# A transformer layer on one core: weight words moved to GpSimd, probability sums parted, and the passage into attention rearranged

## The diff under test

- The parted sums: the four float32 products of a step, 512 columns each, become two sets of four of 256 columns. The first set stays where the whole was; the second comes after the step's last shifted tile.
- The words: GpSimd issues the loads of the packed words and narrows them to 8 bits (before: SyncE's queue and ACT). The 14 items are spread over three chunks in place of two (5, 5 and 4), with three buffers for two.
- The waits on the last stores of q, k and v go from the end of the first stage to SyncE's and GpSimd's programs in attention.
- An exponential of four columns at the end of ACT's first stage brings its table load there.
- PE multiplies eight idle products of 512 columns at the end of the first stage.
- Two lead tiles move from the ninth and tenth output of the last chunk to its second and sixth, and the split of the first unit's maxima with them.
- The scale of the output weights is worked out later: `largest(3)` after the eighth output of chunk 1 (before: the fourth), `spread_max(3)` in chunk 2 (before: chunk 1).

```diff
...
@@ -73,6 +73,10 @@
 GU_ITEMS = 2 * KT
 D_PAIRS = -(-FT // 2)
 WORDS = GU_ITEMS + D_PAIRS
+PARTS_STORES = 16 * (1 + CH * QKM // 4)
+V_STORES = 16 * (1 + TT // 2)
+WBUF = 3
+WORD_SLOTS = [(c, m) for c in (1, 2) for m in (0, 2, 3, 5, 7)] + [(3, m) for m in (0, 2, 4, 6)]
 
 
 def load_qk(eng, t, qk_dram, m, g, b, par):
@@ -105,12 +109,17 @@
 
 def word_loads(e):
 
-    return 16 * sum(max(1, len(word_tiles(i))) for i in range(e % 2, e + 1, 2))
+    return 16 * sum(max(1, len(word_tiles(i))) for i in range(e % WBUF, e + 1, WBUF))
+
+
+def word_item(c, m):
+
+    return WORD_SLOTS.index((c, m)) if (c, m) in WORD_SLOTS else None
 
 
 def lead_tiles(m):
 
-    first, end = (2 * n + max(0, min(n - QKM, 2)) for n in (m, m + 1))
+    first, end = (2 * n + (n > 1) + (n > 5) for n in (m, m + 1))
     return range(first, end)
 
 def max_scores(nc, pe, t, n0, g0, r, halves=range(S // BANK)):
...
@@ -276,25 +285,10 @@
             sp.dma_start(xin[:, 1], x_tiles[:, TPC:2 * TPC, :]).then_inc(x_loaded[1], 16)
             sp.dma_start(wo32[:, :, :], wo.rearrange("(k p) n -> p k n", p=P)).then_inc(wo_loaded, 16)
 
-            def load_words(e):
-                if e >= 2:
-                    sp.wait_ge(nibbles_ready, e - 1)
-                if e < GU_ITEMS:
-                    pieces = [(P, qw_gu[e // 2 * P // PACK:(e // 2 + 1) * P // PACK, e % 2 * INTER:(e % 2 + 1) * INTER], slice(0, INTER))]
-                else:
-                    pieces = [(rows_of(f), qw_d[f * P // PACK:(f * P + rows_of(f)) // PACK, :], slice(i * H, (i + 1) * H))
-                              for i, f in enumerate(word_tiles(e))]
-                for rows, src, cols in pieces:
-                    sp.dma_start(words[0:rows, e % 2, cols], src.unsqueeze(1).broadcast_to([rows // PACK, PACK, cols.stop - cols.start]))\
-                        .then_inc(words_loaded[e % 2], 16)
-
             def stores(c, last=False):
                 for m in range(QKM):
                     sp.wait_ge(lo_ready, c * QKM + m + 3)
                     sp.dma_start(qk_out[m, :, :, ds(c * BANK, BANK)], parts[:, m % 4]).then_inc(parts_stored[m % 4], 16)
-                    e = (c - 1) * QKM + m + 2
-                    if 0 <= e < WORDS:
-                        load_words(e)
                 for j in range(TPC):
                     sp.wait_ge(v_ready, c * TPC + j + 5)
                     sp.dma_start(v_out[:, ds(c * TPC + j, 1), :, :].rearrange("p n g e -> p (n g) e"),
@@ -324,10 +318,6 @@
                 load_v(sp, t, v_dram, 0, g, 0, g)
                 stores(c, c == CH - 1)
             sp.wait_ge(tables_stored, 64)
-            for s in range(4):
-                sp.wait_ge(parts_stored[s], 16 * (1 + CH * QKM // 4))
-            for s in range(2):
-                sp.wait_ge(v_stored[s], 16 * (1 + TT // 2))
 
         @block.gpsimd
         def _(pool):
@@ -354,12 +344,39 @@
                 pool.wait_ge(hi_ready, n + 1)
                 nc.gpsimd.tensor_tensor(parts[:, m % 4, 1], qk32[:, m % 2], parts[:, m % 4, 0], ALU.subtract).then_inc(lo_ready, 1)
 
+            def load_words(e):
+                if e < GU_ITEMS:
+                    pieces = [(P, qw_gu[e // 2 * P // PACK:(e // 2 + 1) * P // PACK, e % 2 * INTER:(e % 2 + 1) * INTER], slice(0, INTER))]
+                else:
+                    pieces = [(rows_of(f), qw_d[f * P // PACK:(f * P + rows_of(f)) // PACK, :], slice(i * H, (i + 1) * H))
+                              for i, f in enumerate(word_tiles(e))]
+                for rows, src, cols in pieces:
+                    pool.dma_start(words[0:rows, e % WBUF, cols], src.unsqueeze(1).broadcast_to([rows // PACK, PACK, cols.stop - cols.start]))\
+                        .then_inc(words_loaded[e % WBUF], 16)
+
+            def nibbles(e):
+                pool.wait_ge(unpacked, e + 1)
+                if e < GU_ITEMS:
+                    to, src = t["nib_gu"][:, e, :], words[:, e % WBUF, :]
+                else:
+                    f, n = word_tiles(e)[0], len(word_tiles(e))
+                    rows = rows_of(f)
+                    to, src = t["nib_d"][0:rows, f:f + n, :].rearrange("p f n -> p (f n)"), words[0:rows, e % WBUF, 0:n * H]
+                nc.gpsimd.tensor_copy(to, src).then_inc(nibbles_ready, 1)
+                if e + WBUF < WORDS:
+                    pool.wait_ge(nibbles_ready, e + 1)
+                    load_words(e + WBUF)
+
             pool.sem_inc(lo_ready, 2)
             for m in range(QKM):
                 qk_rest(0, m)
+                if m >= QKM - WBUF:
+                    load_words(m - (QKM - WBUF))
             for c in range(1, CH):
                 for m in range(QKM):
                     qk_rest(c, m)
+                    if word_item(c, m) is not None:
+                        nibbles(word_item(c, m))
 
             pool.wait_ge(scales_ready, 4)
             for k in range(KT):
@@ -400,16 +417,6 @@
 
             w_high(0)
             act.wait_ge(bias_ready, 1)
-
-            def nibbles(e):
-                act.wait_ge(unpacked, e + 1)
-                if e < GU_ITEMS:
-                    to, src = t["nib_gu"][:, e, :], words[:, e % 2, :]
-                else:
-                    f, n = word_tiles(e)[0], len(word_tiles(e))
-                    rows = rows_of(f)
-                    to, src = t["nib_d"][0:rows, f:f + n, :].rearrange("p f n -> p (f n)"), words[0:rows, e % 2, 0:n * H]
-                nc.scalar.activation(to, src.bitcast(I32), ACT.Copy).then_inc(nibbles_ready, 1)
 
             def chunk(c, first=False, last=False):
                 more = not last
@@ -428,9 +435,6 @@
                                          scale=sc[:, back:back + 1]).then_inc(hi_ready, 1)
                     if m in (1, 4) and first:
                         w_high(1 + m // 4)
-                    e = (c - 1) * QKM + m
-                    if 0 <= e < WORDS:
-                        nibbles(e)
                 if more:
                     for i in range(TPC):
                         x_high(c + 1, i)
@@ -439,6 +443,7 @@
             for c in range(1, CH - 1):
                 chunk(c)
             chunk(CH - 1, last=True)
+            nc.scalar.activation(exp_ready[:, :], std[:, :], ACT.Exp)
             for k in range(KT):
                 act.wait_ge(wo_scaled, k + 1)
                 nc.scalar.activation(wo16[:, 0, k], wo32[:, k, :], ACT.Copy).then_inc(wohi_ready, 1)
@@ -557,8 +562,8 @@
             def unpack(e):
                 rows = P if e < WORDS - 1 else FL
                 cols = INTER if e < GU_ITEMS else len(word_tiles(e)) * H
-                v.wait_ge(words_loaded[e % 2], word_loads(e))
-                nc.vector.tensor_scalar(words[0:rows, e % 2, 0:cols], words[0:rows, e % 2, 0:cols], t["shift"][0:rows, 0:1], 15,
+                v.wait_ge(words_loaded[e % WBUF], word_loads(e))
+                nc.vector.tensor_scalar(words[0:rows, e % WBUF, 0:cols], words[0:rows, e % WBUF, 0:cols], t["shift"][0:rows, 0:1], 15,
                                         ALU.logical_shift_right, ALU.bitwise_and).then_inc(unpacked, 1)
 
             w_low(0)
@@ -635,9 +640,10 @@
                     if not more:
                         for r in lead_tiles(m):
                             maximum(nc, v, t, 0, r)
-                    e = (c - 1) * QKM + m
-                    if 0 <= e < WORDS:
-                        unpack(e)
+                            if r == PASS:
+                                split_max(nc, v, t, 0, 0)
+                    if word_item(c, m) is not None:
+                        unpack(word_item(c, m))
                     if c == 0 and m == 0:
                         other_scales()
                     if c == 0 and m == 2:
@@ -647,7 +653,7 @@
                     if c == 1 and m == 1:
                         v.wait_ge(wo_loaded, 16)
                         magnitude(MO, wo32[:, :, :].rearrange("p k n -> p (k n)"))
-                    if c == 1 and m == 3:
+                    if c == 1 and m == 7:
                         largest(3)
                     if m == (1 if c == 0 else 2) and more:
                         moments(c + 1)
@@ -657,7 +663,7 @@
                         table_rows()
                     if c == 1 and m == 2:
                         unpack_zeros()
-                    if c == 1 and m == 5:
+                    if c == 2 and m == 5:
                         out_scales()
                 for j in range(TPC):
                     if c == 0:
@@ -669,8 +675,6 @@
                     if not more:
                         for r in lead_tiles(QKM + j):
                             maximum(nc, v, t, 0, r)
-                            if r == PASS:
-                                split_max(nc, v, t, 0, 0)
 
         @block.tensor
         def _(pe):
@@ -758,8 +762,10 @@
                             pe.wait_ge(xlo_ready, c * TPC + TPC + 2)
                         for k in range(KT):
                             product(c, m, wp, xp, k)
-                    if c == 1 and m in (2, 4):
```

(49 more changed lines are left out.)

## What the kernel has to compute

```python
def _layernorm(x, axis=-1, eps=1e-05):
    m = jnp.mean(x, axis=axis, keepdims=True)
    v = jnp.var(x, axis=axis, keepdims=True)
    return (x - m) / jnp.sqrt(v + eps)
...
    def _L0_attn_ref(x, attn_qkvw, attn_qkvb, attn_ow, attn_ob):
        ...
        qkv = x @ attn_qkvw + attn_qkvb
        ...
        scores = jnp.einsum('bhqd,bhkd->bhqk', q, k) * scale
        probs = jax.nn.softmax(scores, axis=-1)
        ctx = jnp.einsum('bhqk,bhkd->bhqd', probs, v)
        ctx = jnp.transpose(ctx, (0, 2, 1, 3)).reshape(B, S, H)
        return ctx @ attn_ow + attn_ob
    def _L0_ffn_ref(x, qweight_gu, qzeros_gu, scales_gu, g_idx_gu, qweight_down, qzeros_down, scales_down, g_idx_down):
        ...
        w_gu = _dequant(qweight_gu, qzeros_gu, scales_gu, g_idx_gu)
        inter = jnp.einsum('bsh,hf->bsf', x, w_gu)
        gate, up = (inter[..., :INTER], inter[..., INTER:])
        h = jax.nn.silu(gate) * up
        w_d = _dequant(qweight_down, qzeros_down, scales_down, g_idx_down)
        return jnp.einsum('bsf,fh->bsh', h, w_d)
    x = L0_attn_x
    xn = _layernorm(x, axis=-1)
    x = x + _L0_attn_ref(xn, ...) + _L0_ffn_ref(xn, ...)
```

## Where the time went without the edit

| | value |
|---|---|
| median of 3 runs | 1221.15 us |
| the profiled execution | 1224.29 us, its span 1222.5 us |
| granted TensorE clock, mean | 0.982 |
| PE busy | 1170.4 us (96%) |
| DVE busy | 812.5 us (66%) |
| ACT busy | 715.6 us (59%) |
| POOL busy | 277.7 us (23%) |
| maxima of scores on DVE, 512 tiles | 603.0 us busy, 1219 ns each |
| exponentials on ACT, 1024 tiles | 528.6 us busy |
| sums on PE, 2048 matmul records of 512 columns | 273.5 us busy, 601 ns each |
| idle of DVE before the maxima | 35.6 us, of it 31.6 for PE's scores |
| idle of ACT before the exponentials | 70.0 us |

### Its profile

The page is one execution under the profiler, slowest core; times in us unless marked ns, Lnnn a source line. Parts: engine busy times, 40 slices in busy tenths (PEclk is TensorE's granted clock), DMA queues, the critical chain, the costliest instruction groups (busy, mean ns, idle before and its releaser), DMA issues. The chain is left out here.

```text
span 1222.5 us, 17888 instructions
## 1 busy us (share of the span) xinstructions
PE 1170.4 (96%) x6776; PEld 398.8 (33%) x6776; DVE 812.5 (66%) x883; ACT 715.6 (59%) x1312; POOL 277.7 (23%) x296
## 2 busy tenths in 40 slices
PE   7869897999999999999999999989999999999998
PEld 5324332222222222222222222213444444444443
DVE  6762576999999999999999999922521321331231
ACT  2454443888888888888888888883310310320220
POOL 2222141768684342433000000000600000000000
PEclk9989996999999999999999999999999999999999
DMA  8476542234322222122110111005120020020000
GB/s 262 125 206 153 167 122 74 96 105 138 112 81 62 77 79 70 51 64 58 53 38 25 53 45 53 11 18 174 67 87 17 0 77 26 0 69 34 0 0 34
DMA packets 64751, 91.28 MB, mean 75 GB/s; under 512 B 25284, under 2 KB 33764, under 8 KB 64684
## 3 DMA queue, kind: packets, MB, share of 16 engines
q1 hardware_dynamic: 58636, 73.09, 20.3%
q0 software_dynamic: 4240, 16.95, 4.2%
q10 hardware_dynamic: 1808, 0.35, 0.2%
HBM read 64.25 MB, written 25.82 MB: 74 GB/s over the span
## 5 line engine op out<-in xcount | busy, mean ns | idle before, releaser
L137 DVE TENSOR_REDUCE negmax<-psM 128x1 f32<-128x1024 f32 x512 | 603.0, 1219 | 35.6 <-PE psM L128 31.6
L902 ACT ACTIVATE probs<-psE 128x512 f32<-128x512 f32 x1024 | 528.6, 603 | 70.0 <-PE psE L961 70.0
L961 PE MATMUL psE<-qa,ka 50*128 50x512 f16 x1024 | 309.5, 385 | 12.1 <-ACT probs L902 6.5
L128 PE MATMUL psM<-ka,qa 48*128 48x512 f16 x1024 | 293.7, 383 | 2.9 <-DVE negmax L137 2.9
L973 PE MATMUL psV<-probs,va 128*17 128x512 f32 x2048 | 273.5, 601 | 0.0
L961 PEld LDWEIGHTS psE<-qa,ka 50*128 50x128 f16 x1024 | 76.2, 94 | 353.6 <-ACT probs L902 316.5
L1085 ACT ACTIVATE gated<-psG,sc 128x512 f32<-128x512 f32 (+1 forms) x44 | 30.2, 686 | 214.8 <-PE psU L1157 214.8
L1157 PE MATMUL psG<-xT,wgu 128*128 (+1 forms) x528 | 122.8, 383 | 1.8 <-DVEq L1099 1.8
L1157 PE MATMUL psU<-xT,wgu 128*128 (+1 forms) x528 | 121.1, 379 | 0.0
L1169 PE MATMUL psD<-wd,hT 128*128 128x512 f16 (+1 forms) x528 | 115.3, 379 | 0.0
L1106 DVE SCALAR_TENSOR_TENSOR h<-psU,sc,gated 128x512 f32<-128x512 f32 (+1 forms) x44 | 33.0, 750 | 113.1 <-ACT gated L1085 113.1
(11 more groups left out here) (119 smaller groups left out, 731.5 us busy)
## 6 DMA issues: line engine op xcount, KB each, us to landing
qk_dram<-parts SPq DMA_DIRECT2D x32, 256.0 KB, 2.2
sums_dram<-pv_out SPq DMA_DIRECT2D x32, 256.0 KB, 2.0
qa<-qk_dram SPq DMA_DIRECT2D x96, 64.0 KB, 2.3
ka<-qk_dram SPq DMA_DIRECT2D x96, 64.0 KB, 2.3
words<-in_L_ffn_qweight_gu SPq DMA_DIRECT2D x8, 688.0 KB, 5.8
v_dram<-vst SPq DMA_DIRECT2D x16, 272.0 KB, 4.5
va<-v_dram SPq DMA_DIRECT2D x16, 272.0 KB, 3.2
y<-in_L_attn_x SPq DMA_DIRECT2D x4, 1024.0 KB, 11.7
```

Of the source, the lines that this page charges most:

```text
L128: ins = nc.tensor.matmul(t["psM"][:, r % 2, h * BANK:(h + 1) * BANK], qa[row:row + SPLIT, par, pair, q0:q0 + P], ka[row:row + SPLIT, par, ...
L137: nc.vector.tensor_reduce(t["negmax"][:, (r // PASS) % 2, r % PASS:r % PASS + 1], t["psM"][:, r % 2], axis=AX.X, op=ALU.max, negate=True). ...
L902: nc.scalar.activation(probs[:, k % 3, i], psE[:, exp_slot(k, i) % RING], ACT.Exp, scale=HD ** -0.5).then_inc(ring_free, 1)
L961: nc.tensor.matmul(psE[:, ring_slot(exp_slot(k, i))], ka[row:row + AUG, par, pair, s * P:(s + 1) * P], qa[row:row + AUG, par, pair, half * ...
```

## On the chip

The edit saved 3.4% of the run time.

| | before | after |
|---|---|---|
| median | 1220.99 us (4 runs, 1219.84 to 1224.37) | 1179.15 us (4 runs, 1177.3 to 1182.85) |
| ratio | 1 | 0.9657 (95% interval 0.9626 to 0.9687) |
| span of the profiled execution | 1222.5 us | 1178.0 us |
| start to the first shifted tile of attention | 201.6 | 185.4 |
| from there to the copy of the first unit's sums | 26.1 | 23.2 |

The two spans differ by 44.5 us: 16.2 in the first stage with its passage (the way from the first stage into attention), 2.9 in the first unit, 23.7 in the other 31, and 1.7 behind them, where the change does nothing.

The account below looks back on a forecast made before the run. The prediction took DVE's maxima to bound attention at 2.37 us a step. Gains of 9 + 4 + 7 + 5 = 25 us, less 4 for new waits, gave 1200 us, 8 times in 10 between 1187 and 1214.

Parts of the forecast that it names:

- DVE sets the step, so steps with maxima cannot get shorter: Attention: DVE's maxima at 1.186 us each, two a step, hold a step at 2.37 us while maxima remain.
- the 12 steps without maxima: Last 12 steps of attention: they fall to ACT's 2.07 us, 12 x 0.3 = 4 us gained.
- The edge of a unit loses 0.6 us and a third to two thirds of that comes back: Attention's unit edges: units take 19.58 us against DVE's bound of 18.97; the part regained gives about 9 us over 30 units.
- 13 us in all: Attention's forecast gain: about 9 us at unit edges and 4 us in the last 12 steps.
- Small matmuls could cost PE over 0.1 us a step, and 256 steps then lose 30 us: Attention, strongest opposing case: PE takes the pace from DVE, time near 1232 us; slower by over 0.5% got 0.05.
- The first stage keeps 5 of the 8.4 us of one wait: First stage: moving the output weight's scale a chunk later removes PE's 8.4 us wait; DVE's other work returns part, 5 kept.
- written the words off: First stage: the words leave ACT, which was not the limit; the forecast sum has no term for them.
- The passage from the first stage into attention brings 7 us, 4 of them by the clock that idle products on PE keep up: Passage into attention: table load and awaited stores leave PE's 4.4 us wait, 2 to 3 us; clock staying up, 4 us.
- I took off 4 us for new waits: Whole kernel: 4 us subtracted from the summed gain of 25 us for waits that come in anew.

## Looking back

### Why the prediction was wrong

I forecast 1200 us, 21 us faster, and measured 1179.15, 41.8 us faster. The direction was right, the size was half. The main cause of the outcome is the place of the sums of probabilities times v on TensorE: parted into two halves of 256 columns and put at two places of the step, with nothing else changed, they took the kernel from 1220.5 to 1197.05 us. The second cause is the handling of the packed words: put back alone, it made the kernel after 13.1 us slower.

**DVE sets the step, so steps with maxima cannot get shorter. Wrong, and the step that failed first.** In attention each of 256 steps needs two row maxima from DVE and four exponentials from ACT. I read ten row maxima without a gap in 11.86 us as a cost of 1.186 us each. In the kernel after, fifteen take 17.05 us, which is 1.13 us from start to start. DVE was not at its limit; it followed PE, with waits hidden under the overlap of its records: before, most starts were 1.14 or 1.24 us apart, the longer distance a short wait. The trace of before held the number: three maxima in the first stage took 3.48 us, (3.48 - 1.22) / 2 = 1.13 apart. Two of them make 2.26 us, and the step before was 2.38. With the step at 2.19 DVE falls behind within a unit (eight steps) and catches up at its edge; a unit takes 18.81 us with all its maxima, and 18.77 us where the maxima end after its first third, so DVE still does not set the pace. What held the step before was a loop between PE and ACT. The third of a step's four shifted tiles (the scores that ACT's exponentials read) stood behind 1.05 us of sums, and by then ACT had used up the tiles it had; with three banks for shifted tiles PE could not run further ahead. I had seen this loop, since I used it for the 12 steps without maxima, and should have seen that those steps, without a single maximum, took the same 2.38 us (four exponentials in 2.07 and 0.31 idle). With the halves apart the step is 2.19 us; with the same small matmuls side by side in the old place the kernel took 1205.05 us (one run), against 1179.15. The page "Perfetto Trace Analysis" of the Trainium skill, in "Optimizing Scalar/DVE Operations", says that a profiled instruction's latency includes a part which overlaps with the next instruction; here the trace agrees that there is such an overlap, 1.21 us recorded against 1.13 from start to start.

**The edge of a unit loses 0.6 us and a third to two thirds of that comes back. Wrong in direction.** I had expected the time lost where one unit hands over to the next to shrink. It grew from 0.54 to 1.29 us a unit; ACT's copy now waits 0.81 us for the second half of the sums. I had named this wait and undervalued it. It was outweighed by 8 x 0.19 us from the steps that I held to be fixed. For attention I had 13 us in all, and the parted sums put alone into the kernel before brought 23.5.

**Small matmuls could cost PE over 0.1 us a step, and 256 steps then lose 30 us. The cost came, the loss did not.** Side by side, sixteen records of 256 columns take 1.06 us and eight of 512 take 1.05. Parted in two places they cost more: from one half's start to the next shifted tile 0.56 us, twice, against 0.98 for the whole. And from the shifted tile before to the sums it is 0.31 us, where two shifted tiles follow at 0.23. That is 0.14 + 0.08 = 0.22 us a step. By the same distances PE's own sequence was 0.98 + 0.31 + 3 x 0.23 = 1.98 us a step before (an estimate), so the loop with ACT, at 2.38, left PE 0.40 to spare. PE may well have taken the pace, as I feared, but at 2.19 us a step and thus below the old one. (My 30 us also stand for 0.12 us a step; 256 times 0.1 is 26.) The page "TensorEngine Tiling (Array Packing)" of the Trainium skill says under "Key Properties" that a change of tiling mode drains the engine; the 0.31 against 0.23 fits, but the two kinds of matmul also differ in type and shape, and no run here isolates it.

**The first stage keeps 5 of the 8.4 us of one wait. Too small, and for the wrong reason.** From its start to the end of its last row maximum the first stage is 14.7 us shorter, though executions of nearly the same program differ there by up to 4 us. I followed PE's longest wait, for the scale of the output weights, and did not ask what DVE had been doing: it had waited 6.8 us for packed words just ahead, and 15.7 us more a chunk later. With the scale's steps put back alone the kernel took 1176.99 us, against 1179.15, so with the new handling of the words moving them brought nothing that shows. With the words put back alone, on SyncE's queue with two buffers, in two chunks, narrowed on ACT, it took 1192.25 us. I had written the words off because ACT was not the limit; but DVE's waits for them to land were 30.3 us before and 0.6 us after (60 to 150 us of the span). Which of queue, buffers, places and engine does it stays open.

**The passage from the first stage into attention brings 7 us, 4 of them by the clock that idle products on PE keep up. Too large.** The gap between the last maximum and the first shifted tile shrank from 1.9 to 0.3 us, and the first unit, with the sums left whole, from 26.1 to 23.7 us: 4 us in sum, the table load and the clock among it. The granted clock fell to 0.5 all the same, for 3.4 us in the kernel after, where it was 12.9 us before (from 200 to 215 us). Without the products it fell for 6.8 us, but in one kernel that had them, too; the first unit was 0.5 us longer without them, and the whole kernel, at 1176.28 us in one run, no longer. I priced the clock by how little DVE did in two stretches of 5 us, but in the kernel after, at granted clocks of 0.99 and 0.67, DVE still worked only 2.88 and 3.85 us of such stretches.

**I took off 4 us for new waits.** DVE's waits for the stores of v grew from 8.5 to 19.6 us, in the same stretch of the first stage in which it won 29.7 us on the words; no run prices them by themselves.

### What to carry to other kernels

An engine without gaps in the profile need not be the one that sets the pace: take the distance from start to start, and compare it with the smallest distance anywhere in the trace. If a stretch that lacks this engine's work keeps the same period, the engine was only following. Where one engine feeds another through a short ring, put a long foreign job between the feeding steps in pieces, and look for the price at the edge, where somebody waits for the last piece. And follow the longest wait of the busiest engine back one more step, to what its releaser had waited for.

### What the runs showed of the hardware that I had not expected

- Row maxima of 128x1024 from PSUM are recorded at 1.21 us and start 1.13 us apart where they run closest. Exponentials of 128x512 are recorded at 0.60 us, and four in 2.06 us start (2.06 - 0.60) / 3 = 0.49 apart.
- Four sums of 17 columns in float32 over 256 columns each, in four column groups of the array, hold PE for 0.56 us, and the whole of 512 columns for 0.98 us (495.96 to 496.94 us before). Parting costs some 0.14 us a step here and 0.08 more for the second way in (0.31 for 0.23 us), and paid for itself.
- In the last steps of attention after, which have no maxima, the sums still start 1.09 us apart, and 26 exponentials take 13.94 us, (13.94 - 0.60) / 25 = 0.53 apart, more than the 0.49 above. So neither DVE nor ACT seems to hold the step of 2.19 us, but PE's own sequence, in which 0.53 and 0.56 us follow each other by turns. This is read from the rows, and no run tested it:

```profile
776.01 0.63 PE L990 MATMUL psV<-probs,va 128*17 128x256 f32 x8
776.57 0.60 PE L976 MATMUL psE<-qa,ka 50*128 50x512 f16 x2
777.10 0.63 PE L990 MATMUL psV<-probs,va 128*17 128x256 f32 x8
777.66 0.60 PE L976 MATMUL psE<-qa,ka 50*128 50x512 f16 x2
```
